# One loop over the frames of all six layers in a windowed-attention stack, in place of one loop per layer

### What does this kernel compute?

```
for i in range(DEPTH):                      # DEPTH = 6
    x = attn_layer(shift_tokens(x), Wqkv[i], q_scale[i], k_scale[i], Wo[i]) + x
    x = ffn_layer(shift_tokens(x), ln_g[i], ln_b[i], W1[i], b1[i], W2[i], b2[i]) + x

def attn_layer(x, Wqkv, qs, ksc, Wo):       # 16 heads of 64, windows of 32 tokens
    q, k, v = heads of x @ Wqkv
    q, k = l2norm(q) * qs, l2norm(k) * ksc
    q = q * cos * scale + rotate_half(q) * sin * scale
    k = k * cos / scale + rotate_half(k) * sin / scale
    return local_attention(q, k, v) @ Wo    # own window and the one before
```

### Which lines change?

The loops of the six layers become one. Frames 0 to 2 of layer 0 and the three frames that drain stay written out; all others, q = 3 to 95, are iterations of a single loop, with the layer and the batch computed from q (`q >> 4` and `q & 15`). The waits for weights stand in every frame. The rotary tables get a place for each of the six layers and are all made by POOL after the first stage; DVE waits for all of them once, ahead of its stream. `products` and `ffn_residual` address the layer's row through a register, and `tile_at` wraps by a mask. The semaphore `f_fin` starts at a higher count (`FR`), so that `load_x` can wait for it in every frame with a positive count. The program of SP is not changed.

```
--- before.py
+++ after.py
@@ -37,6 +37,7 @@
 QK_SCALE = 8.0
 ATT1_SCALE = float(D) ** -0.5
 CR = 4
+FR = CR + NT


 CHUNK_COL = [0, INNER, CH, INNER + CH]
@@ -102,7 +103,7 @@
         wo = sb("wo", [P, PAIRS, D])
         qsb = sb("qsb", [P, DEPTH, DH])
         ksb = sb("ksb", [P, DEPTH, DH])
-        tables = sb("tables", [P, 2, 4, TPB, DH])
+        tables = sb("tables", [P, DEPTH, 4, TPB, DH])
         w1c = sb("w1c", [P, 2 * F])
         w2 = sb("w2", [P, 3, D])
         lng = sb("lng", [P, DEPTH])
@@ -217,15 +218,10 @@
         def stream(eng, frame):


-            def layer_frames(L):
-                for f in range(AHEAD):
-                    frame(L * B + f, f, L)
-                with eng.Fori(0, B - 1 - AHEAD) as j:
-                    frame(L * B + j + AHEAD, j + AHEAD, L)
-                frame(L * B + (B - 1), B - 1, L)
-
-            for L in range(DEPTH):
-                layer_frames(L)
+            for f in range(AHEAD):
+                frame(f, f, 0)
+            with eng.Fori(AHEAD, DEPTH * B) as q:
+                frame(q, q & (B - 1), layer_of(q))
             for f in range(AHEAD):
                 frame(DEPTH * B + f, f, DEPTH)

@@ -235,13 +231,17 @@
                 return True
             return f >= back if L == 0 else (L < DEPTH or back > f)

-        def edge(f, L, at):
-
-            return isinstance(f, int) and f == at and not (isinstance(L, int) and L == DEPTH)
+        def layer_of(q):
+
+            return q // B if isinstance(q, int) else (q >> 4).with_bounds(min_val=0, max_val=DEPTH - 1)
+
+        def begins(f, L, at):
+
+            return not isinstance(f, int) or (f == at and L < DEPTH)

         def tile_at(f, back, s):

-            return (f - back) % B * TPB + s if isinstance(f, int) else (f - back) * TPB + s
+            return (f - back) % B * TPB + s if isinstance(f, int) else ((f + (B - back)) & (B - 1)) * TPB + s

         block = ctx.enter_context(nc.Block())

@@ -402,14 +402,14 @@

                 pool.wait_ge(xT_done, q * 2 + (s + CR))
                 if not (isinstance(L, int) and L == 0) or (isinstance(f, int) and f - back == B):
-                    pool.wait_ge(f_fin, q * 2 + (s + 1 - NT + CR))
+                    pool.wait_ge(f_fin, q * 2 + (s + 1 - NT + FR))
                 pool.sem_inc(xs_begun, 1)
                 nc.gpsimd.tensor_copy(xs[:], x[:, at_tile(tile_at(f, back, s)), :].rearrange("p a d -> p (a d)")).then_inc(xs_ready, 1)

             def new_tables(L):
                 for i, scale in ((2, qsb), (0, ksb)):
                     row = scale[:, L:L + 1, :].to_broadcast([P, 2 * TPB, DH])
-                    nc.gpsimd.tensor_tensor(tables[:, L % 2, i:i + 2].rearrange("p a t d -> p (a t) d"),
+                    nc.gpsimd.tensor_tensor(tables[:, L, i:i + 2].rearrange("p a t d -> p (a t) d"),
                                             rope[:, i:i + 2].rearrange("p a t d -> p (a t) d"), row, ALU.mult).then_inc(tables_done, 1)

             def rotary_sum(q, s, c):
@@ -441,10 +441,10 @@
                 pool.wait_ge(f_hab, q * 2 + CR)
                 nc.gpsimd.tensor_tensor(rsf[:], vaf[:], neg_half[:, 0:TPB], ALU.pow).then_inc(f_rstd, 1)

-            def ffn_residual(q, L):
+            def ffn_residual(q):
                 pool.wait_ge(x_upd, q * 2 + (2 + CR))
-                pool.wait_ge(f_fin, q * 2 + CR)
-                nc.gpsimd.tensor_tensor(xb[:], xf[:], b2all[:, L:L + 1, :].to_broadcast([P, TPB, D]), ALU.add).then_inc(f_xb, 1)
+                pool.wait_ge(f_fin, q * 2 + FR)
+                nc.gpsimd.tensor_tensor(xb[:], xf[:], b2all[:, at_tile(layer_of(q)), :].to_broadcast([P, TPB, D]), ALU.add).then_inc(f_xb, 1)

             def ffn_gated(q, s):
                 pool.wait_ge(f_gelu, q + (1 + CR))
@@ -475,7 +475,7 @@
                 if one:
                     normalise(q - 1, 1)
                 if two:
-                    ffn_residual(q - 2, L - 1 if isinstance(f, int) and f < 2 else L)
+                    ffn_residual(q - 2)
                 if new:
                     rotary_sum(q, 1, 0)
                     rotary_sum(q, 1, 1)
@@ -485,12 +485,11 @@
                 if new:
                     rotary_sum(q, 1, 2)
                     rotary_sum(q, 1, 3)
-                if edge(f, L, 2) and L < DEPTH - 1:
-                    new_tables(L + 1)

             pool.wait_ge(b1_out, 16 * DEPTH)
             nc.gpsimd.memset(vw[:, 0, 0, :], 0.0).then_inc(vw_zero, 1)
-            new_tables(0)
+            for L in range(DEPTH):
+                new_tables(L)
             pool.wait_ge(x_full, B)
             pool.sem_inc(xs_begun, 1)
             nc.gpsimd.tensor_copy(xs[:], x[:, 0, :]).then_inc(xs_ready, 1)
@@ -690,8 +689,9 @@
         @block.vector
         def _(dve):
             for s in (red_done, prod_done, guard_done, na_done, nb_done, rn_done, max_done, sub_done, sum_done, inv_done, x_upd,
-                      f_hgb, f_hab, f_fin):
+                      f_hgb, f_hab):
                 dve.sem_inc(s, CR)
+            dve.sem_inc(f_fin, FR)
             for i in range(8):
                 nc.vector.memset(bank[i], 0.0).then_inc(dve_setup, 1)
             dve.wait_ge(c_in_done, 32)
@@ -802,7 +802,7 @@
                 at = 2 - 2 * (c % 2)
                 nc.vector.tensor_tensor(prod[:, c % 2].rearrange("p (w h d) -> p w h d", w=2, d=DH),
                                         G[c % 2][:, None, :].to_broadcast([P, 2, CH]).rearrange("p w (h d) -> p w h d", d=DH),
-                                        tables[:, L % 2, at:at + 2, s, None, :].to_broadcast([P, 2, HPC, DH]),
+                                        tables[:, at_tile(L), at:at + 2, s, :].rearrange("p l w d -> p (l w) d")[:, :, None, :].to_broadcast([P, 2, HPC, DH]),
                                         ALU.mult).then_inc(prod_done, 1)

             def norms(q, s, i):
@@ -878,8 +878,6 @@

             def frame(q, f, L):
                 new, one, two, three = (has(k, f, L) for k in range(4))
-                if edge(f, L, 0):
-                    dve.wait_ge(tables_done, L * 2 + 2)
                 if new:
                     products(q, 0, 0, L)
                 if one:
@@ -903,8 +901,8 @@
                 if one:
                     maxima(q - 1, 1)
                     shifted(q - 1, 1)
-                if edge(f, L, 2):
-                    dve.wait_ge(w1_in, L * 32 + 32)
+                if begins(f, L, 2):
+                    dve.wait_ge(w1_in, layer_of(q - 2) * 32 + 32)
                 if two:
                     ffn_gate(q - 2, 0)
                     ffn_value(q - 2, 0)
@@ -934,8 +932,9 @@
                 if two:
                     ffn_out(q - 2, 0, f, 2)

+            dve.wait_ge(tables_done, 2 * DEPTH)
             stream(dve, frame)
-            dve.wait_ge(f_fin, DEPTH * NT + CR)
+            dve.wait_ge(f_fin, DEPTH * NT + FR)
             for i in range(4):
                 xv = x[:, i * NT // 4:(i + 1) * NT // 4, :].rearrange("p (b t) d -> p b t d", t=TPB)
                 nc.vector.tensor_tensor(xv, xv, gb[:, i * B // 4:(i + 1) * B // 4, None, :].to_broadcast([P, B // 4, TPB, D]),
@@ -1120,7 +1119,7 @@
             def frame(q, f, L):
                 new, one, two, three = (has(k, f, L) for k in range(4))
                 tail = f if isinstance(L, int) and L == DEPTH else None
-                first = edge(f, L, 0)
+                first = begins(f, L, 0)
                 if new:
                     pe.wait_ge(yT_ready, q * 2 + (1 + CR))
                     pe.wait_ge(v_done, q * 2 + CR)
@@ -1146,7 +1145,7 @@
                         pe.wait_ge(f_hTc, (q - 3) * 2 + (2 + CR))
                     turn(q - 1, 1, 0)
                 if three:
-                    pe.wait_ge(f_fin, (q - 3) * 2 + (1 + CR))
+                    pe.wait_ge(f_fin, (q - 3) * 2 + (1 + FR))
                     ffn_down(q - 3, 1)
                 if new:
                     if first:
@@ -1157,7 +1156,7 @@
                     turn(q - 1, 1, 1)
                 if two:
                     if three:
-                        pe.wait_ge(f_fin, (q - 3) * 2 + (2 + CR))
+                        pe.wait_ge(f_fin, (q - 3) * 2 + (2 + FR))
                     project(q - 2, 1)
                 if one:
                     turn(q - 1, 1, 2)
@@ -1196,8 +1195,8 @@
                         pe.wait_ge(f_hab, (q - 3) * 2 + (2 + CR))
                     else:
                         pe.wait_ge(v_done, q * 2 + ((1 if new else 0) + CR))
-                    if edge(f, L, 2):
-                        pe.wait_ge(w1_in, L * 32 + 32)
+                    if begins(f, L, 2):
+                        pe.wait_ge(w1_in, layer_of(q - 2) * 32 + 32)
                     ffn_gates(0)
                     ffn_values(0)
                 if new:
@@ -1235,8 +1234,8 @@
                         pe.wait_ge(f_hab, (q - 2) * 2 + (1 + CR))
                     ffn_values(1)
                 if one:
-                    if edge(f, L, 1):
```

(7 more changed lines are left out.)

50 lines of the change are left out of this document (21 added, 29 removed).

### Where does the old version spend its time?

One profiled execution on the slowest core, in us unless ns is written; L12 is line 12 of the kernel. 1 busy time (PEld: TensorE's weight loads), 2 busy tenths in 40 slices (PEclk: granted clock), 3 DMA queues, 4 the chain that ended last, 5 costly groups with the idle time before them and its releaser, 6 DMA issues.

```text
span 3615.9 us, 157969 instructions
## 1 busy us (share of the span) xinstructions
PE 3365.9 (93%) x64546; PEld 2409.6 (67%) x64546; DVE 2702.8 (75%) x3954; ACT 2418.2 (67%) x4545; POOL 2469.9 (68%) x2110
## 2 busy tenths in 40 slices
PE   5558999999999999999999999999999999999996
PEld 3335676766767776677776677776677776677775
DVE  5657777777777777777777777777777777777774
ACT  2336777766677776677776777776677766677774
POOL 1217777777777777777777777777777777677773
PEclk8779999999999999999999999999999999999998
DMA  3002222222222232222222222223222223222221
GB/s 98 12 16 65 57 55 61 58 74 72 57 63 56 55 83 73 57 54 62 58 68 77 59 62 55 59 68 83 56 55 64 55 55 87 60 60 59 55 62 50
DMA packets 148245, 220.22 MB, mean 61 GB/s; under 512 B 31013, under 2 KB 48563, under 8 KB 148025
## 3 DMA queue, kind: packets, MB, share of 16 engines
q1 hardware_dynamic: 148026, 217.08, 22.4%
HBM read 24.01 MB, written 4.21 MB: 8 GB/s over the span
## 4 chain that ended last, share of the span: by engine, by line
PE 84%; DVE 7%; issue 4%; ACT 3%; POOL 1%; DVEq 0%; SPq 0%; DMA 0%; ACTq 0%; POOLq 0%
PE gp L1029 16%; PE po L1080 11%; PE zp L1087 10%; PE gp L1032 9%; PE simp L1059 7%; PE tp L1040 7%; PE po L1067 5%; DVE prod L803 5%; PE gp L1103 4%; PE gp L1106 3%; PE zp L1117 3%; PE tp L1111 2%; PE simp L1052 2%; PE zp L1099 2%; ACT sq L560 2%
## 5 line engine op out<-in xcount | busy, mean ns | idle before, releaser
L421 POOL TENSOR_TENSOR rsum<-prod 128x512 f32<-128x512 f32 x768 | 975.7, 1275 | 393.7 <-DVE prod L803 382.8
L803 DVE TENSOR_TENSOR prod<-gp,tables 128x1024 f32<-128x1024 f32 x768 | 930.7, 1219 | 73.5 <-ACT sq L560 50.4
L429 POOL TENSOR_TENSOR rsum<-rsum,rn 128x1024 f32<-128x1024 f32 x384 | 726.2, 1902 | 291.8 <-DVE rn L826 291.8
L1029 PE MATMUL gp<-wqkv,yT 128*128 128x512 f32 x1536 | 808.8, 609 | 23.0 <-issue 7.4
L560 ACT ACTIVATE sq<-gp 128x512 f32<-128x512 f32 x768 | 460.1, 599 | 135.8 <-PE gp L1029 134.1
L1040 PEld LDWEIGHTS tp<-ident,rsum 128*128 128x128 f32 x3072 | 361.7, 142 | 268.9 <-issue 132.7
L435 POOL TENSOR_TENSOR pr<-pr,pinv 128x1024 f32<-128x1024 f32 x192 | 365.3, 1903 | 186.6 <-DVE pinv L849 179.0
L1040 PE MATMUL tp<-ident,rsum 128*128 128x128 f32 x3072 | 472.8, 277 | 6.2 <-POOL rsum L429 3.7
L1080 PEld LDWEIGHTS po<-pT,vw 64*64 64x64 f32 x24576 | 382.2, 135 | 123.0 <-issue 111.4
L810 DVE TENSOR_REDUCE n<-sq 128x16 f32<-128x1024 f32 x384 | 464.1, 1209 | 0.0
L1080 PE MATMUL po<-pT,vw 64*64 64x32 f32 x24576 | 407.1, 220 | 34.0 <-issue 33.8
(11 more groups left out here) (242 smaller groups left out, 5087.1 us busy)
## 6 DMA issues: line engine op xcount, KB each, us to landing
vw<-v SPq DMA_DIRECT2D x1152, 128.0 KB, 2.3
vw<-v SPq DMA_DIRECT2D x576, 64.0 KB, 2.0
wqkv<-in_L_ffn_Wqkv SPq DMA_DIRECT2D x24, 256.0 KB, 3.1
wqkv<-in_L_ffn_Wqkv SPq DMA_DIRECT2D x6, 512.0 KB, 3.7
wo<-in_L_ffn_Wo SPq DMA_DIRECT2D x24, 128.0 KB, 3.0
x<-in_L_attn_x SPq DMA_DIRECT2D x4, 512.0 KB, 8.0
out<-x SPq DMA_DIRECT2D x4, 512.0 KB, 4.4
x<-in_L_ffn_W SPq DMA_DIRECT2D x1, 2046.0 KB
```

Of the source, the lines that this page charges most:

```text
L421: nc.gpsimd.tensor_tensor(rsum[:, c].rearrange("p (h x d) -> p h x d", x=2, d=DH // 2), straight, crossed[:, :, ::-1, :], ALU.add).then_in ...
L429: nc.gpsimd.tensor_tensor(both, both, rn[:, 2 * i * HPC:(2 * i + 2) * HPC, None].to_broadcast([P, 2 * HPC, DH]), ALU.mult).then_inc(rot_do ...
L803: nc.vector.tensor_tensor(prod[:, c % 2].rearrange("p (w h d) -> p w h d", w=2, d=DH), G[c % 2][:, None, :].to_broadcast([P, 2, CH]).rearr ...
L1029: last = mm(G[c % 2], yT[:, s, 0:P], wqkv[:, CHUNK_COL[c]:CHUNK_COL[c] + CH], start=True, stop=True)
```

### What were the times without the change?

| | us |
|---|---|
| three runs, median | 3627.0 |
| lowest, highest | 3613.74, 3627.95 |
| the profiled execution, its own time | 3617.73 |
| its span, first to last instruction | 3615.9 |
| PE busy | 3365.9 |
| DVE busy | 2702.8 |
| POOL busy | 2469.9 |
| ACT busy | 2418.2 |

### What did the forecast say?

PE, busy for 93% of the span, was taken as the bound, losing time at edges to incoming code. Edges -58.9, register work +49.3 and tables +7.0 sum to -2.6 us: 3615 us, no change; range 3592 to 3645.

### What happened to the run time?

The kernel needs nearly the same time, 0.42% less.

| | before | after |
|---|---|---|
| median of 5 runs, us | 3627.0 | 3607.95 (3607.4 to 3613.52) |
| ratio of the runs, 95% interval | | 0.9958 (0.9938 to 0.9979) |
| profiled execution / span, us | 3617.73 / 3615.9 | 3607.4 / 3605.6 |
| first chunk of the first frame, us | 262.9 | 270.2 |
| 91 frames from frame 4 of layer 0 on, us | 3128.3 | 3108.7 |

By the ratio the change is a gain of 0.4%, within the 0.5% that I had called no change; by the two medians it is 19 us, 0.5%, a microsecond past the 18 that I had set. 3607.95 us lies inside the range of 3592 to 3645. Profiled execution against profiled execution it is 10.3 us, where the sum gave 2.6.

What follows compares the result with a forecast made beforehand.

Steps and rivals of the forecast that it cites:

- Where the time is lost and what the change removes: Edge frames (15, and 0 to 3 of the next layer) lose time while PE's written-out code comes in; 58.9 us go.
- The rival of loads of weights: The edges' time comes from the layers' loads and would stay: 3674 us; chance 0.04.
- that rival's mechanism: The loop's code doesn't stay: it comes in anew for each frame, 36.12 us each, 3833 us; chance 0.02.
- Register work, 0.53 us a frame: Layer and batch computed from the frame's number in each of 93 looped frames: 49.3 us added.
- PE's loop top: Value for `wq_in` computed ahead of the frame's first matmul, queue empty: 0.17 us a frame, bounds 0.09 and 0.28.
- DVE's first product: Address of `tables` for the layer, between waits and product, passed on to PE's chunk 2: 0.16 us a frame.
- The update: DVE's `update(q - 1, 0)`: the tile's address wraps, an add and a mask more: 0.09 us a frame, bounds 0 and 0.18.
- The product of the second tile: On DVE, one address instruction after the wait for the square: 0.09 us a frame, bounds 0 and 0.19.
- The rest: PE's other waits for weights and values on POOL, mostly covered by queued work: 0.02 us a frame, up to 0.15.
- The rival of hidden register work: Most register work runs while queues hold work, 0.25 us a frame left: 3589 us, deciding below 0.36; chance 0.28.
- that of a chain between DVE and PE: Every wait takes its own instruction and nothing fuses, 0.9 us a frame: 3650 us, deciding above 0.75; chance 0.14.
- Tables, 7.0 us: Ten more table products on POOL ahead of the first `xs` copy, all counting: 7.0 us, bounds 5 and 8.

### Why the prediction came out as it did

- **Where the time is lost and what the change removes: right.** Edge frames are as long as all others, and the queue of PE's edges (q8) moved no packet from 440 to 3500 us; the loops put back bring 35.83 us and the 164 packets again. The rival of loads of weights (3674) is out with that.
- **That the code of one frame stays: right.** With two frames in the body that rival's mechanism is what happens, at 6.2 us a frame where I had priced it at 2.4.
- **Register work, 0.53 us a frame: too much by 0.10.** This is the step that failed, by its sizes; frames of 34.16 lie at the lower end of the 34.1 to 34.4 that I had named. PE's loop top: 0.17 forecast, 0.14 measured by taking it away. DVE's first product: 0.16 and 0.18. The update: 0.09 and 0.12. The product of the second tile: 0.09 and about 0.01; the gates do start later, but the frame doesn't lengthen with that gap (0.08 us of it taken away changed nothing), so the prediction read the gap as if it were on the path. The rest: 0.02 and nothing. Over 93 frames the 0.10 is 9 us, a little more than the 7.7 between the forecast 2.6 us of gain and the measured 10.3; the smaller terms took some 1.5 us of it back. The rival of hidden register work needed 0.36 or less, and that of a chain between DVE and PE 0.75 or more; neither held.
- **Tables, 7.0 us: right**, 6.8 measured, and all of it on the path until the first frame.
- **What I had at nothing:** frame 3, the first iteration, takes 1.7 us more (0.5 of it was in the sum), frames 0 to 2 0.8 more, the first stage 0.45 more, and frame 95 with the drain 0.4 less instead of 0.5 more. In frame 3 most of it is one idle time of PE ahead of its values, with five packets in q8 before and after.

PE's timeline of frame 3 there, in the kernel before:

```profile
387.09 1.13 PE L1032 MATMUL gp<-wqkv,yT 128*128 128x512 f32 x2 [0.39 <-issue]
```

The same in the kernel after:

```profile
396.10 1.98 PE L1031 MATMUL gp<-wqkv,yT 128*128 128x512 f32 x4 [1.56 <-issue]
```

In frame 2 the granted clock is 0.58 over 4 us (345.25 to 349.25) behind an idle time of 1.28 us; before, it stays at 1.00 behind one of the same length. Why PE waits longer there in frame 3, and why the clock fell in only one of the two kernels, is open.

So the forecast of no change held as a sum of -59 and +56 that came out as -59 and +49: two large terms that nearly cancel, one of them mis-sized by a fifth. The -59 rests on 33.73 us for a frame without register work; only the net of the two was measured over the 91 frames (-19.6).

### What carries over to other kernels?

Merging loops so that code repeats pays on an engine whose written-out code comes in too slowly, but only while the body stays resident: count the instructions of the engine with the longest program before unrolling or doubling a body. Put the back edge, and the register work of waits and addresses, behind an instruction that keeps the engine busy (a chunk, a long product) instead of ahead of one that somebody waits for; here moving the back edges was worth 59 us over the 91 frames (3108.70 to 3049.63), three times what they gained by the merge. A gap in front of an instruction is a cost only if the next wait doesn't make it good: take the cause away for one run before counting it.

### What was unexpected in the hardware?

- A back edge to PE code that is no longer there cost 4.0 us of idle PE, and 4.4 us at half the clock behind it.
- DVE's loop top costs 0.1 us more or less by layer, with the same instructions; I put it on where the code lies, untested. With the register work of the change the looped frames of layers 1, 3 and 5 still take 34.03 (374.28/11) and those of the others up to 34.17 (375.86/11) when each layer has a loop of its own.
- Work put into POOL's idle time was not free: 1.5 us of table products in each of six steps lengthened the first stage by 7.0 and 9.2 us in two places (first stages that were not touched end within 3.7 us of one another), through DVE and, in the step read, PE's clock.
